# The entry of a second attention block, rebuilt as four chunks shared by four engines

## The edit

DVE now adds a part of four tiles and takes its moments before the next part; `bn_aggr` forms mean and variance of a tile in one instruction. POOL takes roots of 4 columns at a time and multiplies them by the negated means. ACT normalises 14 of the 16 tiles, with scale and bias, into `h`, and writes `hT` for 7 of 8 batches; DVE does the last two tiles and the last batch. PE transposes four tiles at a time, with a chunk's query projection behind the chunk's `hT`; the fourth one stands behind the block scores. The block sums are in four parts. Of the 8 picked blocks DVE copies 5 and ACT 3. The keys of the first two batches are projected one batch at a time into two banks, and the first values into a third, so that they no longer wait for the keys' eviction.

```diff
-        def dve_moe_add(dve):
+        def dve_shared_add(dve):
...
+        def dve_entry(dve):
+            m, s = moe, ln[2]
...
+            def add(c):
                 dve.wait_ge(s_x[c], 32)
                 part_ = slice(4 * c, 4 * c + 4)
                 g = by_batch(routed[:, part_, :])
                 dve.tensor_tensor(g, g, gb[:, 2 * c:2 * c + 2], ALU.mult).then_inc(m["added"], 1)
                 dve.wait_ge(m["added"], 2 * c + 3)
                 dve.tensor_tensor(x[:, part_, :], x[:, part_, :], routed[:, part_, :], ALU.add).then_inc(m["added"], 1)
-            dve.wait_ge(m["added"], 2 + 2 * NCHUNK)
...
+            def moments(c):
+                tiles_ = range(4 * c, 4 * c + 4)
+                ts, n = slice(4 * c, 4 * c + 4), s["fold0"] + LN2_FOLD * c
+                dve.wait_ge(m["added"], 2 * c + 4)
+                for t in tiles_:
+                    dve.bn_stats(stats[:, t, :], x[:, t, :]).then_inc(s["stat"], 1)
+                for t in tiles_:
+                    dve.wait_ge(s["stat"], s["stat0"] + t + 1)
+                    dve.bn_aggr(lnt[:, 1:7:5, t], stats[:, t, :]).then_inc(s["fold"], 1)
+                dve.wait_ge(s["fold"], n + 4)
+                dve.tensor_scalar(lnt[:, 5, ts], lnt[:, 6, ts], EPS, None, ALU.add).then_inc(s["fold"], 1)
+                dve.tensor_scalar(lnt[:, 2, ts], lnt[:, 1, ts], -1.0, None, ALU.mult).then_inc(s["fold"], 1)
+
+            def block_sums(c):
+                dve.wait_ge(m["hT"], NCHUNK + 2 * c + 2)
+                dve.tensor_reduce(sums[:, 16 * c:16 * c + 16],
+                                  hT[:, 512 * c:512 * (c + 1)].rearrange("p (n k) -> p n k", k=BLK), AX_X, ALU.add)\
+                   .then_inc(sel["sum"], 1)
+
+            for c in range(NCHUNK):
+                add(c)
+                moments(c)
+            block_sums(0)
+            block_sums(1)
+            dve.wait_ge(s["root"], s["root0"] + LN2_ROOT * NCHUNK)
+            for t in (NT - 2, NT - 1):
+                dve.tensor_scalar(h[:, t, :], x[:, t, :], lnt[:, 1, t:t + 1], lnt[:, 7, t:t + 1],
+                                  ALU.subtract, ALU.mult).then_inc(s["xn_late"], 1)
+            block_sums(2)
+            dve.wait_ge(s["tr"], NCHUNK)
+            dve.tensor_scalar(hT[:, (NB - 1) * SEQ:NB * SEQ], ps_pv[:, SEQ:2 * SEQ],
+                              modc[:, 1, CA, NB - 1:NB], modc[:, 1, SA, NB - 1:NB], ALU.mult, ALU.add).then_inc(m["hT"], 1)
+            block_sums(3)
+
+        def pool_entry(pool):
+            s = ln[2]
+            for c in range(NCHUNK):
+                ts, n = slice(4 * c, 4 * c + 4), s["root0"] + LN2_ROOT * c
+                pool.wait_ge(s["fold"], s["fold0"] + LN2_FOLD * c + 6)
+                pool.tensor_tensor(lnt[:, 7, ts], lnt[:, 5, ts], half[:, ts], op=ALU.pow).then_inc(s["root"], 1)
+                pool.wait_ge(s["root"], n + 1)
+                pool.tensor_tensor(lnt[:, 0, ts], lnt[:, 2, ts], lnt[:, 7, ts], op=ALU.mult).then_inc(s["root"], 1)
+
+        def pe_entry(pe):
+            s = ln[2]
+
+            def transposed(c):
+                late = 2 * (c == NCHUNK - 1)
+                pe.wait_ge(s["xn"], s["xn0"] + 4 * c + 4 - late)
+                if late:
+                    pe.wait_ge(s["xn_late"], 2)
+                if c >= 2:
+                    pe.wait_ge(moe["hT"], NCHUNK + 2 * (c - 1))
+                for k in range(4):
+                    bank = ps_pv if late and k >= 2 else ps_nat[c % 2]
+                    tr = pe.transpose(bank[:, k * P:(k + 1) * P], h[:, 4 * c + k, :], ident[:])
+                tr.then_inc(s["tr"], 1)
+
+            pe.wait_ge(mod[1]["bc_read"], 2)
+            transposed(0)
+            pe.wait_ge(blk["consts"], 8)
+            for c in range(NCHUNK - 1):
+                pe_block_queries(pe, c)
+                transposed(c + 1)
+
+        def pe_block_queries(pe, c):
+            pe.wait_ge(moe["hT"], NCHUNK + 2 * c + 2)
+            pe.matmul(ps[:, 2 + c, :], wqk_hd[:, 0, :], hT[:, c * 512:(c + 1) * 512], start=True, stop=True)\
+              .then_inc(blk["q_mm"], 1)
+
+        def act_entry(act):
+            s = ln[2]
+
+            def normal(c):
+                act.wait_ge(s["root"], s["root0"] + LN2_ROOT * (c + 1))
+                for t in range(4 * c, min(4 * c + 4, NT - 2)):
+                    act.activation(h[:, t, :], x[:, t, :], ACT.Identity, bias=lnt[:, 0, t:t + 1], scale=lnt[:, 7, t:t + 1])\
+                       .then_inc(s["xn"], 1)
+
+            def modulate(c):
+                act.wait_ge(s["tr"], c + 1)
+                for q in range(2 - (c == NCHUNK - 1)):
+                    b = 2 * c + q
+                    act.activation(hT[:, b * SEQ:(b + 1) * SEQ], ps_nat[c % 2][:, q * SEQ:(q + 1) * SEQ], ACT.Identity,
+                                   bias=modc[:, 1, SA, b:b + 1], scale=modc[:, 1, CA, b:b + 1]).then_inc(moe["hT"], 1)
+
+            act.wait_ge(mod[1]["col_done"], 1)
+            for c in range(NCHUNK):
+                normal(c)
+                modulate(c)
+                if 0 < c < NCHUNK - 1:
+                    act_block_queries(act, c - 1)
+            act_block_queries(act, NCHUNK - 2)
+
+        def act_block_queries(act, c):
+            act.wait_ge(blk["q_mm"], c + 1)
...
         def pe_block_qk(pe):
-            pe.wait_ge(sel["sum"], 1)
+            pe.wait_ge(sel["sum"], NCHUNK)
...
                                start=b == 0, stop=b == NB - 1)
             mm.then_inc(sel["mm"], 1)
+            pe_block_queries(pe, NCHUNK - 1)
...
             dve.wait_ge(sel["picked"], 2)
+            copy_blocks(dve, mybir.EngineType.DVE, range(DVE_BLOCKS))
+
+        DVE_BLOCKS = 5
+
+        def copy_blocks(eng, kind, these):
+
             blocks = lambda a: a.rearrange("p (b i n) -> p b i n", b=NB, i=NBLK)
-            for i in range(NBLK):
-                best = nc.values_load(best_at[i:i + 1, 0:1], engines=[mybir.EngineType.DVE], min_val=0, max_val=NBLK - 1,
+            for i in these:
+                best = nc.values_load(best_at[i:i + 1, 0:1], engines=[kind], min_val=0, max_val=NBLK - 1,
                                       skip_runtime_bounds_check_because="the line above bounds it")
-                dve.tensor_copy(blocks(h_sel)[:, :, i, :],
-                                blocks(hT[:])[:, :, ds(best, 1), :].rearrange("p b i n -> p b (i n)"))\
-                   .then_inc(sel["copied"], 1)
-
+                dst = blocks(h_sel)[:, :, i, :]
+                src = blocks(hT[:])[:, :, ds(best, 1), :].rearrange("p b i n -> p b (i n)")
+                if kind == mybir.EngineType.DVE:
+                    eng.tensor_copy(dst, src).then_inc(sel["copied"], 1)
+                else:
+                    eng.activation(dst, src, ACT.Copy).then_inc(sel["copied"], 1)
+
+        def act_select(act):
+            act.wait_ge(sel["picked"], 2)
+            copy_blocks(act, mybir.EngineType.Activation, range(DVE_BLOCKS, NBLK))
...
+        def values_bank(b):
+            return B_KV if b else B_MISC
...
+            def first_keys(b):
+                if b:
+                    pe.wait_ge(m["q_sb"], 4)
+                pe.matmul(FIRST_KEYS[b], wqk_hd[:, 1, :], h_sel[:, b * SEQ:(b + 1) * SEQ], start=True, stop=True)\
+                  .then_inc(m["k_mm"], 1)
+
             def values(b):
-                if b % 2 == 0:
-                    pe.wait_ge(m["k_exp"], 4 * (b // 2) + 4)
+                if b == 0:
+                    pe.wait_ge(sel["score"], 1)
+                elif b == 1:
+                    pe.wait_ge(m["k_exp"], 4)
+                elif b % 2 == 0:
+                    pe.wait_ge(m["k_exp"], 4 * (b // 2) + 8)
...
-                        mm = pe.matmul(B_KV[32 * a:32 * a + 32, i * 32:(i + 1) * 32], h_sel[:, at:at + BLK],
+                        mm = pe.matmul(values_bank(b)[32 * a:32 * a + 32, i * 32:(i + 1) * 32], h_sel[:, at:at + BLK],
...
                 pe.wait_ge(m["q_sb"], b // 2 + 1 if b else 4)
-                pe.wait_ge(m["k_exp"], 4 * (b // 2) + 4)
+                pe.wait_ge(m["k_exp"], 4 * (b // 2) + 8 if b else 4)
...
             pe.wait_ge(sel["copied"], NBLK)
-            keys(0)
+            first_keys(0)
             values(0)
+            first_keys(1)
             for s in range(NB + 3):
...
+        FIRST_KEYS = [B_KV[:, 0:SEQ], ps[:, 5, 0:SEQ]]
...
+                act.wait_ge(m["k_mm"], c + 2)
                 for a in range(4):
                     act.activation(kexp[:, a, c * 512:(c + 1) * 512], B_KV, ACT.Copy, scale=kmask[:, a:a + 1])\
+                       .then_inc(m["k_exp"], 1)
+
+            def first_keys(b):
+                act.wait_ge(m["k_mm"], b + 1)
+                for a in range(4):
+                    act.activation(kexp[:, a, b * SEQ:(b + 1) * SEQ], FIRST_KEYS[b], ACT.Copy, scale=kmask[:, a:a + 1])\
                        .then_inc(m["k_exp"], 1)
...
-            for c in range(4):
-                queries(c)
+            act_block_queries(act, NCHUNK - 1)
```

(62 more changed lines are left out.)

## The computation

```python
x = x + gb * L0_ffn(h)                       # routed + shared experts of the first layer
h = layernorm(x) * (1 + ca) + sa             # second layer, entry of its attention
Q, K, V = heads(h @ W_Q), heads(h @ W_K), heads(h @ W_V)
Qp, Kp = Q.reshape(B, H, 8, 32, D).mean(3), K.reshape(B, H, 8, 32, D).mean(3)
score = einsum('bhid,bhjd->bhij', Qp, Kp).mean((0, 1))
idx = top_k(score, 1)                        # one key block for each query block
O = softmax(Qb @ K[idx] / sqrt(D)) @ V[idx]
x = x + ga * (O @ W_O)
```

## The kernel as it stood

| what | us |
|---|---|
| median of three runs | 476.81 |
| profiled execution, its own time | 473.8 |
| its span on the chip | 471.9 |
| PE busy | 369.9 (78%) |
| DVE busy | 295.1 (63%) |
| ACT busy | 223.8 (47%) |
| POOL busy | 163.0 (35%) |
| from the landing of the routed rows to the first softmax's first instruction | 287.84 to 326.20 |
| PE's mean granted clock, as a share of full speed, 295 to 318 us / 318 to 326 us | 0.50 / 0.94 |

### Its profile

The page is one execution under the profiler, slowest core; times in us unless marked ns, Lnnn a source line. Parts: engine busy times, 40 slices in busy tenths (PEclk is TensorE's granted clock), DMA queues, the critical chain, the costliest instruction groups (busy, mean ns, idle before and its releaser), DMA issues.

```text
span 471.9 us, 10886 instructions
## 1 busy us (share of the span) xinstructions
PE 369.9 (78%) x4184; PEld 232.5 (49%) x4184; DVE 295.1 (63%) x672; ACT 223.8 (47%) x455; POOL 163.0 (35%) x226
## 2 busy tenths in 40 slices
PE   2878899999999997889889974265987625767656
PEld 2454555555555554655556554033665513445535
DVE  6545567777777525378745565555677634787870
ACT  5411566666666663442233334125555426567540
POOL 4630000153255356027347783200010132464622
PEclk9977799999999999899999998559799966899985
DMA  6323121110212096001223203000000000000000
GB/s 162 55 35 48 22 33 53 52 53 3 76 54 75 26 302 173 0 13 50 73 72 89 66 3 89 0 1 1 4 5 4 5 0 0 0 11 20 15 23 23
DMA packets 21689, 21.14 MB, mean 45 GB/s; under 512 B 2983, under 2 KB 16043, under 8 KB 21640
## 3 DMA queue, kind: packets, MB, share of 16 engines
q1 hardware_dynamic: 20136, 18.35, 15.3%
q0 software_dynamic: 1504, 2.12, 1.3%
HBM read 12.80 MB, written 6.27 MB: 40 GB/s over the span
## 4 chain that ended last, share of the span: by engine, by line
PE 56%; DVE 18%; ACT 9%; issue 7%; DMA 4%; POOL 3%; SPq 1%; DVEq 1%; ACTq 0%; POOLq 0%
PE ps L763 9%; PE ps L748 8%; PE ps L852 7%; PE ps L1358 4%; PE ps L1221 2%; DMA arena<-arena 2%; PE ps L1373 2%; DVE arena L1273 2%; DVE arena L2040 2%; PE ps L1546 2%; PE ps L1232 2%; DVE arena L2036 2%; PE ps L1537 1%; DVE arena L2031 1%; ACT arena L1972 1%
## 5 line engine op out<-in xcount | busy, mean ns | idle before, releaser
L950 DVE TENSOR_REDUCE arena<-ps 128x2 f32<-128x512 f32 x128 | 82.7, 687 | 40.0 <-PE ps L748 39.3
L1023 ACT ACTIVATE arena<-ps 128x512 f32<-128x512 f32 x128 | 69.6, 595 | 39.2 <-PE ps L763 39.1
L748 PE MATMUL ps<-arena 32*128 32x256 f32 x512 | 82.4, 426 | 3.2 <-DVE arena L950 1.8
L763 PE MATMUL ps<-arena 32*128 32x256 f32 x512 | 72.3, 411 | 1.2 <-ACT arena L740 0.9
L748 PEld LDWEIGHTS ps<-arena 32*128 32x128 f32 x512 | 52.5, 196 | 9.2 <-DVE arena L950 3.0
L763 PEld LDWEIGHTS ps<-arena 32*128 32x128 f32 x512 | 44.9, 190 | 22.1 <-issue 19.3
L852 PE MATMUL ps<-arena 128*9 128x256 f32 (+1 forms) x512 | 39.9, 385 | 0.7 <-ACT arena L1032 0.7
L1186 POOL DMA_INDIRECT routed<-arena x31 | 32.9, 1062 | 21.5 <-DVE arena L1415 12.2
L1221 PE MATMUL ps<-hT,weights 128*128 128x512 f32 x64 | 31.6, 626 | 0.0
L1714 POOL TENSOR_TENSOR x<-x,arena 128x256 f32<-128x256 f32 x8 | 5.8, 731 | 73.1 <-DVE arena L1684 73.1
L1888 PE MATMUL ps<-wmod,arena 128*128 128x352 f32 x64 | 24.0, 524 | 4.4 <-ACT arena L1958 3.6
(11 more groups left out here) (282 smaller groups left out, 785.4 us busy)
## 6 DMA issues: line engine op xcount, KB each, us to landing
arena<-arena SPq DMA_DIRECT2D x34, 64.0 KB
slots<-zeros SPq DMA_DIRECT2D x8, 258.0 KB, 8.9
arena<-slots SPq DMA_DIRECT2D x16, 129.0 KB, 2.2
bc<-mod_rows SPq DMA_DIRECT2D x8, 256.0 KB, 3.0
weights<-in_wgu SPq DMA_DIRECT2D x8, 256.0 KB, 3.7
x<-in_x SPq DMA_DIRECT2D x4, 256.0 KB, 5.1
weights<-in_wdn SPq DMA_DIRECT2D x2, 512.0 KB, 7.6
arena<-routed SPq DMA_DIRECT2D x4, 256.0 KB, 3.7
```

The source lines that it names most:

```text
L748: return pe.matmul(NAT_BANK[(4 * group + j) % 3][:, qt * SEQ:(qt + 1) * SEQ], qp[32 * r_:32 * r_ + 32, b // 2, g, at + qt * P:at + (qt + 1 ...
L763: return pe.matmul(t_bank(4 * group + r_)[:, kt * SEQ:(kt + 1) * SEQ], kp[32 * r_:32 * r_ + 32, b // 2, g, at + kt * P:at + (kt + 1) * P], ...
L950: dve.tensor_reduce(by_head[:, :, NAT_ROWS[j], g2], NAT_BANK[fill % 3].rearrange("p (t k) -> p t k", t=TPB), AX_X, ALU.max).then_inc(s["na ...
L1023: act.activation(prob[fill % 10], t_bank(fill), ACT.Exp, scale=SCALE).then_inc(s["exp"], 1)
```

## On the chip

The kernel now needs 1.3% less time.

The changed kernel takes 470.46 us (median of four runs, 468.37 to 471.36); the kernel before takes 477.04 us in the same comparison. The ratio is 0.9871, with a 95% interval of 0.9834 to 0.9908: 6.2 us off by the ratio, 6.58 between the medians. The profiled execution of the changed kernel took 468.37 us, with a span of 466.6 us.

A forecast was written before the change was run, and what follows sets the result against it. The prediction held that no engine is full and time is a chain of steps, each waiting for all of the one ahead. Norm 2.9, copies 1.4 and start 1.0 sum to 5.3 us off: 471.4 us, range 467.5 to 475.0.

The forecast's parts named there:

- 2.9 for the norm: Landed routed rows to end of block sums: chunks overlap, so the block sums end near 310.2 us, 2.9 us sooner.
- 1.4 for the copies: Picked blocks' copies: eight took 4.2 us, five on DVE take 2.6 beside ACT's three; 1.3 to 1.6 us off.
- 1.0 for the start of the batches: First keys to softmax: of 2 us gained, about 1.0 is left because PE is expected at half clock.
- the step that named its pace: Norm loop: ACT and PE hand each chunk to and fro in 4.2 us, longer than DVE's 3.7, so ACT sets pace.
- two evictions of 0.6: Norm, between chunks: two query evictions of 0.6 us each fall between ACT's chunks.
- DVE, forecast at 3.7 us a chunk: Norm on DVE: add 1.5 us, moments, aggregates and two small folds 2.2, an estimate; about 3.7 a chunk.
- ACT from 293.0: Norm: the first chunk's root of 4 columns takes 1.03 us, so ACT starts near 293.0.
- 2.9 for the last chunk: End of the norm: the last chunk is split between ACT and DVE and takes about 2.9 us.
- the 310.2 that it wrote: End of the norm: block sums end near 310.2 us, against 313.12 before.
- a gain of about 2 us from splitting the first keys and values: Start: first keys' evictions shrink from 2.42 us to about 1.6, values no longer behind them; 2 us before clock loss.
- Behind the start nothing changed: Batches after the first softmax: they run as before, with no gain or loss in the sum.
- The worst case that the prediction named: First two or three batches: low clock persists and ACT's order delays the last chunk; gain lost plus 2 us, 479 us.

## Looking back

### Why the prediction was right

The forecast was 5.3 us off, to 471.4 us; 6.2 us off and 470.46 us were measured. Its sum was 2.9 for the norm, 1.4 for the copies, 1.0 for the start of the batches.

**The main cause is that the norm's steps overlap.** Before, DVE added all routed rows, took all moments, and only then did POOL, DVE, PE and ACT form the transposed activations: 25.28 us from the landing of the rows to the end of the block sums. With four chunks ACT normalises the first while DVE adds the second, and the stage takes 21.66 us. With the very same instructions, but ACT held until the roots of all four chunks were there, the stage took 29.60 us and the kernel 481.03 us, slower than the 476.82 of the kernel before. With the chunked norm alone, copies and first keys as before, the kernel took 473.07 us: 3.75 us less between the medians, 3.4 by the ratio (1.0 to 5.9).

**The norm was forecast at 22.4 us and took 21.66, but the step that named its pace was wrong, and that the pace came out is luck.** The prediction had ACT set the pace, at 4.2 us a chunk: four tiles normalised (1.7), four transposes (1.3), two evictions (1.0), hand-offs (0.2), one after the other. Of the query projections it counted only two evictions of 0.6. The chunks did come 4.10 and 4.24 us apart, but what stood on the chain was PE's query projection of 2.04 to 2.08 us between one chunk's evictions and the next chunk's transposes, while ACT had normalised the next chunk beside it and waited. So a term that the prediction left out took the place of one that it had counted, and of nearly the same size. With the projections taken out of the norm it took 19.36 us, and the chunks' evictions started 3.82 and 3.76 us apart: there the loop runs as the prediction described it. With the same norm, but its third projection at the full clock, it took 20.63 us, so 1 us of these differences can be the clock's. DVE, forecast at 3.7 us a chunk, needed 3.11 for the first and 2.78 for the others, since four aggregates take 0.36 us. The prediction's own terms (ACT from 293.0, three chunks of 4.2, two evictions of 0.6, 2.9 for the last chunk) add up to 309.7 us for the end of the block sums, 0.5 sooner than the 310.2 that it wrote.

**The copies gave 1.42 us, as forecast, for a reason that the prediction left out.** In the kernel before, the projections of the queries held PE until 320.75 us and the last copy ended at 320.37. With the copies shared there and nothing else changed, the copies ended 2.89 us after the selection, the keys still waited 1.2 us for PE, and the time stayed: 477.01 against 476.82 us. In the changed kernel three of the four projections run inside the norm, so the keys start right behind the last copy.

**The start gave 1.06 us, as forecast, and for the reason forecast: a gain of about 2 us from splitting the first keys and values, less what the half clock takes back.** In the changed kernel PE had 0.56 of its full clock there, and before 1.00, when the run of projections (5.58 us) stood just ahead. With the old keys under the low clock (the chunked norm alone) the start took 7.28 us. Read that way, the split is worth 7.28 - 4.77 = 2.5 us and the lost clock costs 7.28 - 5.83 = 1.45. At the full clock, from the start of the keys to the softmax, the split took 3.50 us (the changed kernel with all projections back behind the norm) and the old order 5.63 (the kernel before with shared copies): 2.1 us. The Trainium skill's page "TensorE: Matmul & The Clock Gate" (section "What's actually happening") says that a gate passes half the pulses to a PE that has been idle of late and all of them to one that has been busy; the traces agree. In this window the granted clock was 0.50 to 0.56 in the three kernels with three projections inside the norm, whose PE was busy for 0.21 us of 2.87, 0.22 of 4.28 and 1.17 of 2.88 during the copies ahead. It was 0.94 to 1.00 in the three in which all four projections stood just ahead of the keys, whose PE was busy all through the copies (4.29, 2.89 and 2.88 us).

**The selection was not in the sum and gave 0.46 us.** The projections of the block sums took 0.63 us instead of 1.08, at the full clock instead of the half one. In the kernel without the overlap, which has the same order of work on PE, they took 1.08 again, so this part is not one to count on.

**Behind the start nothing changed, as forecast.** The two profiled executions differ by 2.51 us there, in favour of the one before, but with only the copies shared, and so the same instructions behind the start, 148.44 us passed, against 145.70 before and 148.21 after. The worst case that the prediction named, the low clock lasting through the next two or three batches, did not come: over the 57 us behind the start PE's granted clock was 0.91, against 0.93 over 55 us before. The four stages alone give 6.56 us, and the medians 477.04 - 470.46 = 6.58; so close a match is chance, since the spans of the two traced executions differ by only 5.3 us.

Left open: why the rows landed later in some executions, behind code that no edit touched: by 3 us in the traced one of the kernel without overlap, about what that kernel was slower than its stages say; what the split of the first keys and values is worth in the kernel's time, since it was never run alone; and whether the order with the projections behind the norm is truly the faster one (468.59 against 470.46 us, the intervals overlap).

### What to carry to other kernels

When a stage is a chain of steps on different engines, cut it in chunks, and price it by the loop that a chunk must pass on the slowest in-order queue, with whatever else was put into that queue; here it was PE with the query projections, not ACT with the most steps. Before two engines share a step, look what else ends at the same moment: shared alone, the copies paid nothing, because the query projections that ended with them still held PE. Moving those matmuls is not shown to pay either: with them put back behind the norm and the rest as changed, the kernel took 468.59 us against 470.46, no slower. Work moved ahead into idle time also moves the clock: PE's projections cost 2.05 us each at the half clock inside the norm, and the start behind lost the full clock that it had when their run stood just ahead, 1.45 us.

### What the hardware showed unexpectedly

POOL's power of 4 columns took 1.38 to 1.41 us in the first three chunks and 1.01 in the last. The changed kernel's timeline:

```profile
289.70 0.68 DVE L1172 TENSOR_TENSOR arena<-arena,bc 128x512 f32<-128x512 f32 x1
289.87 1.41 POOL L1215 TENSOR_TENSOR lnt<-lnt,half 128x4 f32<-128x4 f32 x1 [2.09 <-DVE lnt L1187]
290.42 0.69 DVE L1174 TENSOR_TENSOR x<-x,arena 128x512 f32<-128x512 f32 x1
...
298.04 0.68 DVE L1191 TENSOR_REDUCE stats<-hT 128x16 f32<-128x512 f32 x1
298.21 1.01 POOL L1215 TENSOR_TENSOR lnt<-lnt,half 128x4 f32<-128x4 f32 x1 [1.12 <-DVE lnt L1187]
```

In the first three chunks DVE ran a multiplication and an addition with both operands in SBUF beside it; in the last, a block sum with one operand. With DVE idle beside it, in the kernel whose ACT waits for all four roots, the last power took 1.01 us as well. The Trainium skill's page "SBUF — State Buffer" (section "SBUF: two separate sides") says that DVE and GpSimd share a port pair as an exclusive lock, which a DVE instruction with two SBUF inputs takes against a GpSimd instruction that reads SBUF. The direction agrees: 0.4 us longer. That the loser waits for the whole of the other's instruction is not seen here for DVE, whose addition took 0.69 us beside the power, as it did in the kernel before with POOL idle. The very first addition did take longer, 0.99 to 1.00 us in all six traces, and it began while POOL was in a copy of 256 columns; whether that copy is the cause was not tested.
